# Two chunks of rows mixed on four quarters of the array, and a new order on ScalarE, in the heads stage

## The chip, the cores and the metric

One core of a Trainium2 chip. The metric is the device time of one execution of the program in microseconds, and the time of a kernel is the median of its runs. The kernel before took 24736.63 us (3 runs, 24732.04 to 24738.34). Engines: PE is TensorE (matmul), PEld its weight loads, DVE is VectorE, ACT is ScalarE, POOL is GpSimd, SP is SyncE, which issues the DMAs of layer 0.

## The reference

Two layers on x of shape (8, 128, 128, 128): 8 images of 128 channels and 128x128 pixels. Layer 0 adds to x a frequency branch and a spatial branch, layer 1 a state-space scan. The change is in one term of layer 0's frequency branch, `out_f`:

```
xf = jnp.fft.fft2(x)
qf = xf.reshape(b, HEADS, hd, h * w)            # 8 heads of 16 channels
qn = _l2norm_lastdim(qf)
attn_f = jnp.einsum('bhcn,bhdn->bhcd', qn, qn) * temp_f[None]
attn_f = jax.lax.complex(softmax(attn_f.real), softmax(attn_f.imag))
out_cplx = jnp.einsum('bhcd,bhdn->bhcn', attn_f, qf)
out_f = jnp.abs(jnp.fft.ifft2(out_cplx)).reshape(b, c, h, w)
...
fsa = _conv(jnp.concatenate([out_f, out_f_l], axis=1), projf_w)
```

A channel of `out_f` depends on the 16 channels of its own head alone, so the mix of channels is block diagonal: no weight joins the channels 0 to 63 with the channels 64 to 127.

## The kernel before

Layer 0 runs image by image (`image(b, more)`, one copy of it for each engine), layer 1 after all eight images. Each engine runs its own list of instructions in the order written; there is no planner, and semaphores (`count(...)`, waited for as `s_x.at(b, n)`: n of them in image b) are all that ties the engines together. The stages of an image: forward transform, Gram matrix and gates, inverse transform of the gated spectrum (the inverse stage, `inverse1`, `inverse2`, `zcopy`, `join`; its results are stored by SP as `gated`), **the heads stage**, the q/k convolutions, and the out stage (`chunk_loop` on SP, the last `pair_loop` on PE), which adds both branches and x.

The heads stage computes `out_f` in 32 chunks of 4 image rows (`NK = 32`), by `rows_loop`. For chunk n:

- ACT, `take_rows` (L1678): copies 4 rows of all channels out of the padded image into the one buffer `rowbuf`.
- PE, `turn` (L1407): 4 transposes into PSUM bank 0. DVE, `turned_rows` (L909): copies that to the one buffer `turned`.
- SP (L1184): loads the chunk's 512 KB of shift matrices into `kbuf`, two buffers.
- PE (L1432): 8 fp32 matmuls (16 records in the trace), real part to bank 1, imaginary part to bank 2. Called the shift here.
- ACT (L1705) and DVE (L922, L924, L926): copy both parts to `shifted` as fp16, each in a high and a low half. L924 needs ACT's copy. PE's next shift needs all of these and the next `turned`.
- PE, `mix` (L1414): 12 fp16 matmuls of 128x128 weights and 512 columns, one chunk behind the shift; real result to bank 3 or 5, imaginary to bank 4 or 6.
- ACT, `squares` (L1687): squares both into `sq2`. DVE, `add_squares` (L915, instruction L917): adds them. ACT, `root` (L1694): square root into `OF`, which lies in `region`.
- DVE (L688) also takes the statistics of 4 rows of the next image, if there is one.

ACT's order in a chunk is root of chunk n-3, `take_rows` of chunk n+1, copy of chunk n, squares of chunk n-2. DVE's is L922, L924, L926, `turned_rows` of chunk n+1 (L913), the addition for chunk n-2 (L917), the statistics. PE's is shift n, turn n+1, mix n-1.

After the last root SP stores `OF` to HBM as `heads` and then loads the kernels of the next stage over it. In the out stage SP loads for each of 32 chunks a piece of `gated`, one of `heads` (L1217, one DMA of 128 rows of 2 KB) and one of x; PE waits for the piece of `heads` (`sof`, L1581) before the second of the two fp32 matmuls that end a chunk. ACT's table of functions is loaded once for each change of function set; in an image the square root is needed in step 1 of the inverse stage, Exp in step 6 of it, and the square root again from the first `root` of the heads stage on.

Of the kernel before, what the change touches and what calls it, by code (L numbers as in the profile page):

```python
# [27 lines left out]
F16 = mybir.dt.float16  # L28
ALU = mybir.AluOpType
# [3 lines left out]
P = 128  # L33
# [99 lines left out]
def layer0(nc, B, x, table, shift_d, w, wts, y_d, of_d, hidden_d, x1, gn2):  # L133
# [3 lines left out]
    with ctx:  # L137
# [78 lines left out]
        shifted = [wk(1024 + 2048 * i, 1024).bitcast(F16).rearrange("p (c s n) -> p c s n", c=2, s=2) for i in range(2)]  # L216
# [387 lines left out]
        s_imh = count("s_shifted_imag_high", NK)  # L604
        s_o = count("s_heads_mixed", NK)
# [43 lines left out]
        def rows_loop(eng, body, peeled=1):  # L649
            for i in range(peeled):  # L650
                body(2 * i, 0)
                body(2 * i + 1, 1)
            with eng.Fori(peeled, NK // 2 - 1) as i:
                body(i * 2, 0)
                body(i * 2 + 1, 1)
            body(NK - 2, 0)
            body(NK - 1, 1)

# [17 lines left out]
        def _(dve):  # L676
# [52 lines left out]
            def image(b, more):  # L729
# [185 lines left out]
                def add_squares(kk):  # L915
                    dve.wait_ge(s_os.sem, s_os.at(b, 2 * kk + 2))
                    V.tensor_tensor(sq2[0], sq2[0], sq2[1], ALU.add).then_inc(s_oa.sem, 1)  # L917

                def body(kk, par):
                    dve.wait_ge(s_sh.sem, s_sh.at(b, kk + 1))  # L920
                    dve.wait_ge(s_o.sem, s_o.at(b, kk - 1))
                    V.tensor_scalar(shifted[par][:, 1, 0], bk[2][:, :], HSCALE, None, ALU.mult).then_inc(s_imh.sem, 1)  # L922
                    dve.wait_ge(s_shr.sem, s_shr.at(b, kk + 1))
                    V.scalar_tensor_tensor(shifted[par][:, 0, 1], bk[1][:, :], HSCALE, shifted[par][:, 0, 0], ALU.mult, ALU.subtract)  # L924
                    dve.wait_ge(s_imh.sem, s_imh.at(b, kk + 1))
                    V.scalar_tensor_tensor(shifted[par][:, 1, 1], bk[2][:, :], HSCALE, shifted[par][:, 1, 0], ALU.mult, ALU.subtract).then_inc(s_shi.sem, 1)  # L926
                    if not (isinstance(kk, int) and kk == NK - 1):
                        turned_rows(kk + 1)
                    if not (isinstance(kk, int) and kk < 2):
                        add_squares(kk - 2)  # L930
                    if more:
                        next_rows(b + 1, kk, par)

                turned_rows(0)
                rows_loop(dve, body)
                add_squares(NK - 2)
                add_squares(NK - 1)
# [200 lines left out]
        def _(sp):  # L1138
# [23 lines left out]
            def image(b, more):  # L1162
# [19 lines left out]
                def body(kk, par):  # L1182
                    sp.wait_ge(s_sh.sem, s_sh.at(b, kk - 1))
                    sp.dma_start(kbuf3[par], shift_d[:, rows4(kk * 4), :]).then_inc(s_kl[par], 16)  # L1184
                    if more:
                        next_rows(b + 1, kk, par)

                rows_loop(sp, body)
# [20 lines left out]
                def body(kk, par, vrow):  # L1209
# [7 lines left out]
                    sp.dma_start(of[par], of_d[0:1, :, bass.ds(kk * 512, 512)].rearrange("a c n -> (a c) n")).then_inc(sof[par], 16)  # L1217
# [25 lines left out]
        def _(pe):  # L1243
# [42 lines left out]
            def image(b, more):  # L1286
# [127 lines left out]
                def mix(kk, par):  # L1414
                    pe.wait_ge(s_shr.sem, s_shr.at(b, kk + 1))
                    pe.wait_ge(s_shi.sem, s_shi.at(b, kk + 1))

                    pe.wait_ge(s_os.sem, s_os.at(b, 2 * kk - 2))
                    o_re, o_im = bk[3 + 2 * par][:, :], bk[4 + 2 * par][:, :]
                    for o, terms in ((o_re, ((0, 0), (2, 1))), (o_im, ((0, 1), (1, 0)))):  # L1420
                        for n_, (w_, part) in enumerate(terms):
                            for wh, ph in ((0, 0), (0, 1), (1, 0)):
                                m = mm(o, mix16[:, w_, wh, :], shifted[par][:, part, ph, :], start=(n_ == 0 and wh == 0 and ph == 0), stop=(n_ == 1 and wh == 1))
                    m.then_inc(s_o.sem, 1)

                def body(kk, par):
                    first, last = (isinstance(kk, int) and kk == i for i in (0, NK - 1))
                    pe.wait_ge(s_trc.sem, s_trc.at(b, kk + 1))
                    pe.wait_ge(s_kl[par], b * (8 * NK) + (kk - par) * 8 + 16)
                    pe.wait_ge(s_shr.sem, s_shr.at(b, kk))  # L1430
                    pe.wait_ge(s_shi.sem, s_shi.at(b, kk))
                    for j in range(4):  # L1432
                        for s in range(2):
                            m = mm(bk[1 + s][:, j * P:(j + 1) * P], turned[:, j * P:(j + 1) * P], kbuf3[par][:, j, s * P:(s + 1) * P], start=True, stop=True)
                    m.then_inc(s_sh.sem, 1)
                    if not last:
                        turn(kk + 1)
                    if not first:
                        mix(kk - 1, 1 - par)
# [1043 lines left out]
```

## Time and profile before

| | |
|---|---|
| median of 3 runs | 24736.63 us |
| profiled execution | 24735.58 us, its span 24733.8 us |
| granted clock over the span | 0.958 |
| busy | PE 90%, PEld 53%, DVE 81%, ACT 53%, POOL 50% |
| table loads on ACT in layer 0 | 47 of 1283 ns |

The profile is of one execution. Times in it run from the first instruction. Layer 0 takes about the first 11,200 us. A row of a timeline gives the start in us, the duration, engine, line, operation, what is written and read, and in brackets how long the engine had been idle before it and what ended that. Consecutive instructions of one kind are one row (xN). Every ACT instruction has line L1603 and nearly every matmul L1245, which are helpers; what they are is read from what they write and read. Ends of matmuls are modelled.

### The profile page before, as it was taken

Reading aid. Unit: us, or ns where it says so; the run is one execution under the profiler, and the core shown is the slowest. Engines: PE = TensorE matmul, PEld = TensorE weight load, DVE = VectorE, ACT = ScalarE, POOL = GpSimd, SP = SyncE. Lnnn points to the kernel's source line nnn. Section 1 sums busy time; section 2 is a strip of 40 time slices with the busy share of each in tenths; the row PEclk is TensorE's granted clock in tenths of the full one; section 3 lists DMA queues with packets and bytes.
Section 4 is the critical chain, followed back from the end, with each engine's and each line's share of the span. In section 5 each row is a group of like instructions: output and inputs, shape, how many; then the busy total and the mean of one; then the engine's idle time right before and its main releaser. Section 6 shows DMA issues by size and latency. Waiting matters only on the chain.

```text
span 24733.8 us, 334228 instructions
## 1 busy us (share of the span) xinstructions
PE 22335.2 (90%) x109537; PEld 13126.4 (53%) x109537; DVE 20109.3 (81%) x24473; ACT 13210.5 (53%) x18807; POOL 12334.0 (50%) x4613
## 2 busy tenths in 40 slices
PE   5999999899999999998888888888888888888888
PEld 4777777786877777783333333333333333333333
DVE  4666667565666666578999999999999999999999
ACT  2223131423223231416777777777777777777776
POOL 0000000000000000007999999999999999999998
PEclk8999999999999999999999999999999999999999
DMA  3132221304031222214444444444444444444444
GB/s 104 37 93 70 82 82 49 115 29 127 17 107 47 85 79 78 72 44 168 167 174 183 166 193 169 166 190 169 166 193 165 193 166 167 188 169 169 190 167 163
DMA packets 866718, 3187.99 MB, mean 129 GB/s; under 512 B 68266, under 2 KB 340027, under 8 KB 579771
## 3 DMA queue, kind: packets, MB, share of 16 engines
q1 hardware_dynamic: 866234, 3181.78, 35.0%
q8 instruction: 276, 4.52, 0.1%
q14 instruction: 208, 1.70, 0.0%
HBM read 2885.04 MB, written 296.49 MB: 129 GB/s over the span
## 4 chain that ended last, share of the span: by engine, by line
PE 33%; DVE 9%; issue 6%; ACT 4%; DMA 2%; DVEq 0%; ACTq 0%; POOL 0%; SPq 0%; POOLq 0%
PE yp L2095 16%; PE pj L2051 8%; DVE hid L2318 4%; DVE hid L2324 3%; PE pj L2080 2%; PE pj L2110 2%; PE pj L2068 2%; PE pj L2059 2%; PE yp L2087 1%; ACT t L2177 1%; DMA img<-x 1%; DMA bc<-bc_rows 1%; DVE delta L2360 1%; ACT xn L2191 1%; ACT du L2225 1%
## 5 line engine op out<-in xcount | busy, mean ns | idle before, releaser
L2426 POOL TENSOR_TENSOR hid<-hid,bc 128x2048 f32<-128x2048 f32 x2048 | 7808.2, 3813 | 923.1 <-DVE carry L2332 920.3
L2095 PE MATMUL yp<-hid,ident 128*128 128x512 f32 x16384 | 7354.4, 598 | 434.6 <-POOL hid L2426 434.6
L2400 POOL TENSOR_SCALAR_AFFINE_SELECT ident<-ident 128x128 f32<-128x128 f32 x1 | 0.3, 292 | 11215.6 <-DVE ident L2285 11215.6
L2095 PEld LDWEIGHTS yp<-hid,ident 128*128 128x128 f32 x16384 | 3043.1, 189 | 4639.8 <-issue 3961.8
L2318 DVE TENSOR_TENSOR_SCAN hid<-da,carry,t 128x512 f32<-128x512 f32 x3968 | 4858.1, 1266 | 110.9 <-DVE carry L2332 5.6
L2324 DVE TENSOR_TENSOR_SCAN hid<-t,carry,hid 128x512 f32<-128x512 f32 x3968 | 4829.2, 1259 | 31.6 <-ACT t L2166 30.5
L2419 POOL TENSOR_TENSOR hid<-bc,du 128x1024 f32<-128x1024 f32 x2048 | 4092.7, 1998 | 199.6 <-PE yp L2095 172.6
L2166 ACT ACTIVATE t<-delta,v_a 128x512 f32<-128x512 f32 x4096 | 2659.5, 681 | 1571.9 <-DVE hid L2324 1568.8
L1245 PE MATMUL bk<-region 128*128 128x256 f16 (+2 forms) x30640 | 3379.3, 266 | 57.9 <-ACT region L1603 40.2
L2051 PE MATMUL pj<-xn,w_x 128*128 128x512 f32 x4096 | 2376.4, 734 | 1071.3 <-ACT xn L2191 1024.1
L1245 PE MATMUL bk<-work,region 128*128 128x256 f16 x27336 | 3175.6, 274 | 23.6 <-DVE region L1090 20.5
L1245 PEld LDWEIGHTS bk<-region 128*128 128x128 f16 (+2 forms) x30640 | 2830.4, 102 | 648.3 <-issue 184.1
L1245 PEld LDWEIGHTS bk<-work,region 128*128 128x128 f16 x27336 | 2657.5, 100 | 505.1 <-issue 67.2
L2177 ACT ACTIVATE t<-bc 128x1024 f32<-128x1024 f32 x2048 | 2097.2, 1024 | 1443.6 <-DVE hid L2318 1392.5
L2154 ACT ACTIVATE da<-delta,v_a 128x512 f32<-128x512 f32 x4096 | 2703.7, 707 | 0.3 <-DVE delta L2360 0.3
L2304 DVE TENSOR_TENSOR t<-t,du 128x1024 f32<-128x1024 f32 x2048 | 2479.7, 1211 | 257.6 <-ACT t L2177 257.6
L1603 ACT ACTIVATE work<-work 128x512 f32<-128x512 f32 (+3 forms) x656 | 696.2, 1061 | 3131.1 <-DVE work L961 1416.6
L2051 PEld LDWEIGHTS pj<-xn,w_x 128*128 128x128 f32 x4096 | 942.6, 237 | 2452.4 <-issue 2442.8
L972 DVE COPY work<-bk 128x512 f32<-128x512 f32 x640 | 442.6, 692 | 1767.7 <-PE bk L1245 1767.7
L1603 ACT ACTIVATE region<-work 128x512 f32 (+2 forms) x384 | 646.7, 1684 | 2187.3 <-DVE work L961 1572.1
L1603 ACT ACTIVATE work<-bk 128x512 f32<-128x512 f32 (+3 forms) x1768 | 948.0, 594 | 1122.3 <-PE bk L1245 1062.0
L1245 PE MATMUL bk<-work 128*128 128x128 f32 (+1 forms) x9216 | 1434.1, 314 | 49.0 <-DMA work<-in_shift_d 24.8
(290 smaller groups left out, 22363.7 us busy)
## 6 DMA issues: line engine op xcount, KB each, us to landing
bc<-bc_rows SPq DMA_DIRECT2D x1024, 2048.0 KB, 7.2
work<-in_shift_d SPq DMA_DIRECT2D x256, 512.0 KB, 3.8
work<-in_x SPq DMA_DIRECT2D x256, 256.0 KB, 2.7
work<-in_x SPq DMA_DIRECT2D x128, 512.0 KB, 5.3
xpad<-in_x SPq DMA_DIRECT2D x32, 2048.0 KB, 12.5
gated<-work SPq DMA_DIRECT2D x256, 256.0 KB, 2.4
region<-gated SPq DMA_DIRECT2D x256, 256.0 KB, 2.9
region<-heads SPq DMA_DIRECT2D x256, 256.0 KB, 3.1
```

The lines of the kernel that those rows point to most:

```text
L1245: mm = lambda *args, **kw: nc.tensor.matmul(*args, skip_group_check=True, **kw)
L1603: cp = lambda o, i, f=ACT.Copy, **kw: nc.scalar.activation(o, i, f, **kw)
L2051: m = nc.tensor.matmul(pj[h][:, :], w_x[:, t, h * P:(h + 1) * P], xn[:, t:t + CH], start=(t == 0), stop=(t == K4 - 1))
L2095: m = nc.tensor.matmul(yp[:, h, :], ident[:, :], hid[:, k % 4, n, :], start=False, stop=(g == G - 1 and n == 3), skip_group_check=True)
L2154: m = nc.scalar.activation(da[:, k % 2, j, :], delta[:, q, h, :], ACT.Exp, scale=v_a[:, h, 4 * g + j:4 * g + j + 1])
L2166: m = nc.scalar.activation(t1[:, j, :], delta[:, q, h, :], ACT.Exp, scale=v_a[:, h, 4 * g + 2 + j:4 * g + 3 + j])
L2177: nc.scalar.activation(t0[:, :, :], bc[:, g, 0, 0:2, :], ACT.Copy).then_inc(s_t0.sem, 1)
L2304: nc.vector.tensor_tensor(t0[:, :, :], t0[:, :, :], du[:, q, h, :].unsqueeze(1).broadcast_to([P, 2, CH]), ALU.mult).then_inc(s_m.sem, 1)
L2318: m = nc.vector.tensor_tensor_scan(hid[:, k % 4, j, :], da[:, k % 2, j, :], t0[:, j, :], first(j), ALU.mult, ALU.add)
L2324: m = nc.vector.tensor_tensor_scan(o, t1[:, j - 2, :], o, first(j), ALU.mult, ALU.add)
L2419: nc.gpsimd.tensor_tensor(hid[:, k % 4, 2:4, :], bc[:, g, 0, 2:4, :], du[:, q, h, :].unsqueeze(1).broadcast_to([P, 2, CH]), ALU.mult).then ...
L2426: nc.gpsimd.tensor_tensor(hid[:, k % 4, :, :], hid[:, k % 4, :, :], bc[:, g, 1, :, :], ALU.mult).then_inc(s_hc.sem, 1)
```

## The change

The heads stage now takes two chunks at a time, a pair m of 16: the chunk of rows m and the one 16 chunks further down (`place`). Turn, shift and the copies stay as they were, one chunk after the other (chunk n = 2m + blk).

- The mix of a pair uses the two 64x64 blocks on the diagonal of the weights. For each term it issues four matmuls of 64 rows and 64 columns: channel half r on array rows 64r to 64r+63, chunk blk on array columns 64blk to 64blk+63. The results of channel half r go to bank 3+2o+r, o = 0 for the real part and 1 for the imaginary part. In the place of 12 matmuls a chunk there are 24. The real part is mixed behind the shift of the first chunk of the next pair, the imaginary part behind that of the second.
- ACT's order in a chunk is now the copy of chunk n, `take_rows` of chunk n+2, `root(m-2, blk)`, `squares(m-1, blk)`.
- DVE adds the squares of a pair, both halves, in the first chunk of a pair alone.
- ACT runs one square root on a column of ones behind Exp in step 6 of the inverse stage, on data that nothing reads.
- `shifted` and `sq2` have four buffers; one `shifted` lies where the last results of the inverse stage lay, so ACT and DVE wait in chunk 3 for their stores.
- `OF` has another layout: a partition holds both channel halves' values for one of the two chunks. The out stage's load of `heads` is therefore four DMAs of 64 rows, each row in four pieces of 256 bytes.

The diff, cut to its core:

```
-        sq2 = [wk(2048 + 512 * i, 512) for i in range(2)]
+        sq2 = [wk(o, 512) for o in (2048, 2560, 10624, 11136)]
-        OF = region[:, 0:HW].rearrange("p (a h) -> p a h", h=P)
+        OF = region[:, 0:HW].rearrange("p (r a h) -> p r a h", r=2, h=64)
+        place = lambda m, blk: m + NM * blk          # NM = NK // 2
...
 DVE
+                def add_squares(m):
+                    for r in range(2):
+                        dve.wait_ge(s_os.sem, s_os.at(b, 4 * m + 3 + r))
+                        V.tensor_tensor(sq2[2 + r], sq2[r], sq2[2 + r], ALU.add).then_inc(s_oa.sem, 1)
+                def body(m, mp):
+                    for blk in range(2):
+                        n_ = 2 * m + blk
...
+                        if not (isinstance(n_, int) and n_ == NK - 1):
+                            turned_rows(n_ + 1)
+                        if blk == 0 and not (isinstance(m, int) and m < 2):
+                            add_squares(m - 2)
+                        if more:
+                            next_rows(b + 1, n_, blk)
 SP, out stage
-                    sp.dma_start(of[par], of_d[0:1, :, bass.ds(kk * 512, 512)].rearrange("a c n -> (a c) n")).then_inc(sof[par], 16)
+                    for r in range(2):
+                        for blk in range(2):
+                            part = of[par].rearrange("p (a h w) -> p a h w", a=4, h=2)[64 * r:64 * r + 64, :, blk, :]
+                            sp.dma_start(part, of_d[0:1, 64 * blk:64 * blk + 64, bass.ds(kk * 256 + r * 8192, 256)].rearrange("a c (j w) -> (a c) j w", w=64)).then_inc(sof[par], 16)
 PE
+                def mix(m, mp, o):
+                    if o == 0:
+                        pe.wait_ge(s_shr.sem, s_shr.at(b, 2 * m + 2))
+                        pe.wait_ge(s_shi.sem, s_shi.at(b, 2 * m + 2))
+                    pe.wait_ge(s_os.sem, s_os.at(b, 4 * m - 2 + 2 * o))
+                    for n_, (w_, part) in enumerate((((0, 0), (2, 1)), ((0, 1), (1, 0)))[o]):
+                        for wh, ph in ((0, 0), (0, 1), (1, 0)):
+                            for r in range(2):
+                                rows_ = slice(64 * r, 64 * r + 64)
+                                for blk in range(2):
+                                    x_ = mm(bk[3 + 2 * o + r][64 * blk:64 * blk + 64, :], mix16[rows_, w_, wh, rows_], shifted[2 * mp + blk][rows_, part, ph, :], ...)
+                    x_.then_inc(s_o.sem, 1)
+                def body(m, mp):
+                    for blk in range(2):
...
+                        if not (isinstance(m, int) and m == 0):
+                            mix(m - 1, 1 - mp, blk)
 ACT
                         small_act(VL["f_max"], sq[0], sq[1], ACT.Exp, bias=col(15), accum_out=col(16))
+                        cp(col(30), k["ones"][:, 0:1], ACT.Sqrt)
+                def squares(m, o):
+                    act.wait_ge(s_o.sem, s_o.at(b, 2 * m + 1 + o))
+                    if o == 0:
+                        act.wait_ge(s_oa.sem, s_oa.at(b, 2 * m))
+                    else:
+                        act.wait_ge(s_of.sem, s_of.at(b, 2 * m))
+                    for r in range(2):
+                        cp(sq2[2 * o + r], bk[3 + 2 * o + r][:, :], ACT.Square, ...).then_inc(s_os.sem, 1)
+                def root(m, r):
+                    act.wait_ge(s_oa.sem, s_oa.at(b, 2 * m + r + 1))
+                    cp(OF[:, r, :, bass.ds(m * 4, 4)], sq2[2 + r].rearrange("p (j a) -> p a j", j=4), ACT.Sqrt).then_inc(s_of.sem, 1)
+                def body(m, mp):
+                    for blk in range(2):
+                        n_ = 2 * m + blk
...
+                        cp(shifted[2 * mp + blk][:, 0, 0], bk[1][:, :], scale=HSCALE).then_inc(s_shr.sem, 1)
+                        if not (isinstance(m, int) and m == NM - 1):
+                            take_rows(n_ + 2, place(m + 1, blk))
+                        if not (isinstance(m, int) and m < 2):
+                            root(m - 2, blk)
+                        if not (isinstance(m, int) and m == 0):
+                            squares(m - 1, blk)
...
+                root(NM - 2, 0)
+                squares(NM - 1, 0)
+                root(NM - 2, 1)
+                squares(NM - 1, 1)
+                root(NM - 1, 0)
+                root(NM - 1, 1)
```

## Rows read from the trace of the kernel before

**Rows 1.** Busy us by engine (instructions), clock, DMA share, GB/s; heads stage, second image.
```profile
1900.00:1950.00 50.00, 48.79 (x318) 34.33 (x317) 37.00 (x60) 31.25 (x51) 0.00 (x0) 1.00 0.54 157
```
**Rows 2.** Who waited for whom, us 1900 to 2000: us in total, times, longest.
```profile
ACT region L1603 <- DVE work L917: 35.2, 21, 1.7
DVE work L922 <- PE bk L1245: 27.0, 20, 1.6
```
**Rows 3.** Timeline of two chunks of the heads stage, second image.
```profile
1941.38 1.57 ACT L1603 ACTIVATE work<-bk 128x512 f16<-128x512 f32 x3 [0.44 <-PE bk L1245]
...
1941.40 0.69 DVE L922 TENSOR_SCALAR work<-bk 128x512 f16<-128x512 f32 x1 [1.63 <-PE bk L1245]
...
1942.01 0.69 DVE L924 SCALAR_TENSOR_TENSOR work<-bk,work 128x512 f16<-128x512 f32 x1
...
1943.22 0.68 DVE L913 COPY work<-bk 128x512 f32<-128x512 f32 x1
...
1943.95 1.90 PEld L1245 LDWEIGHTS bk<-work 128*128 128x128 f32 x16 [0.19 <-DVE work L913]
...
1944.63 1.11 ACT L1603 ACTIVATE region<-work 128x512 f32 x1 [1.67 <-DVE work L917]
...
1945.65 0.62 ACT L1603 ACTIVATE work<-xpad 128x512 f32 x1
...
1946.17 0.69 DVE L922 TENSOR_SCALAR work<-bk 128x512 f16<-128x512 f32 x1 [1.07 <-PE bk L1245]
...
1946.32 0.66 PE L1411 MATMUL bk<-ctab,work 128*128 128x128 f32 x4 [0.28 <-ACT work L1603]
...
1946.81 4.54 PE L1245 MATMUL bk<-work 128*128 128x512 f16 x28
...
1951.52 0.69 DVE L922 TENSOR_SCALAR work<-bk 128x512 f16<-128x512 f32 x1 [1.64 <-PE bk L1245]
```
**Rows 4.** Matmuls by shape (rows*columns), layer 0: busy us, mean ns; idle before.
```profile
L1245 PE MATMUL bk<-work 128*128 128x512 f16 x3072 | 703.9, 379 | 0.0
...
L1245 PE MATMUL bk<-region,work 128*128 128x512 f32 x956 | 452.3, 594 | 6.6 <-DMA region<-heads 5.5 <-DMA region<-gated 1.0
...
L1245 PE MATMUL bk<-work,ctab 64*128 64x512 f32 x1024 | 244.8, 596 | 12.3 <-ACT work L1603 12.1
...
L1245 PE MATMUL bk<-xpad,w1t 128*8 128x512 f32 x512 | 65.6, 594 | 0.0
```
**Rows 5.** As rows 1, at the start of the heads stage.
```profile
1880.00:1890.00 10.00, 7.83 (x43) 6.30 (x44) 5.83 (x10) 1.78 (x4) 0.00 (x0) 0.83 0.43 131
```
**Rows 6.** Timeline at the end of the heads stage: last L922 and last root.
```profile
2037.10 0.69 DVE L922 TENSOR_SCALAR work<-bk 128x512 f16<-128x512 f32 x1 [1.09 <-PE bk L1245]
...
2045.67 1.08 ACT L1603 ACTIVATE region<-work 128x512 f32<-128x512 f32 x1 [0.76 <-DVE work L917]
```
**Rows 7.** Timeline of the inverse stage around Exp, second image.
```profile
1837.71 1.28 ACT L1603 ACT_TABLE_LOAD   x1
...
1839.40 1.79 ACT L1603 ACTIVATE work<-bk 128x256 f32<-128x256 f32 x4
...
1840.61 2.06 PE L1245 MATMUL bk<-ctab,region 64*128 64x128 f32 x32 [0.61 <-DVE work L860]
```
**Rows 8.** Timeline of the out stage, second image: loads, and PE's last matmuls of a chunk.
```profile
1461.05 0.33 SPq L1217 DMA_DIRECT2D region<-heads  x1
...
1461.57 0.33 SPq L1218 DMA_DIRECT2D region<-in_x  x1
...
1465.27 0.19 PEld L1245 LDWEIGHTS bk<-region,work 128*128 128x128 f32 x1 [0.24 <-issue]
```
**Rows 9.** DMA issues of the page: KB each, median us to landing.
```profile
gated<-work SPq DMA_DIRECT2D x256, 256.0 KB, 2.4
region<-heads SPq DMA_DIRECT2D x256, 256.0 KB, 3.1
```
**Rows 10.** As rows 1, in the gate stage of the second image.
```profile
1790.00:1800.00 10.00, 5.63 (x16) 2.25 (x14) 8.03 (x5) 7.41 (x11) 0.00 (x0) 1.00 0.00 1
```

More of the change, by code:

```diff
@@ L657, in rows_loop, with heads_loop @@
             body(NK - 1, 1)
+        NM = NK // 2
+        place = lambda m, blk: m + NM * blk
+        def heads_loop(eng, body):
+            body(0, 0)
+            body(1, 1)
+            with eng.Fori(1, NM // 2 - 1) as i:
+                body(i * 2, 0)
+                body(i * 2 + 1, 1)
+            body(NM - 2, 0)
+            body(NM - 1, 1)
         def pair_loop(eng, body):
@@ L1412, in turn @@
                     m.then_inc(s_tr.sem, 1)
[L1414 to L1439, printed above, removed]
+                def mix(m, mp, o):
[3 more added lines that the diff above has]
+                    pe.wait_ge(s_os.sem, s_os.at(b, 4 * m - 2 + 2 * o))
+                    pe.sem_inc(s_mix.sem, 1)
+                    for n_, (w_, part) in enumerate((((0, 0), (2, 1)), ((0, 1), (1, 0)))[o]):
[3 more added lines that the diff above has]
+                                for blk in range(2):
+                                    x_ = mm(bk[3 + 2 * o + r][64 * blk:64 * blk + 64, :], mix16[rows_, w_, wh, rows_], shifted[2 * mp + blk][rows_, part, ph, :], start=(n_ == 0 and wh == 0 and ph == 0), stop=(n_ == 1 and wh == 1))
+                    x_.then_inc(s_o.sem, 1)
@@ new lines, in body @@
+                def body(m, mp):
+                    for blk in range(2):
+                        n_ = 2 * m + blk
+                        pe.wait_ge(s_trc.sem, s_trc.at(b, n_ + 1))
+                        pe.wait_ge(s_kl[blk], b * (8 * NK) + m * 16 + 16)
+                        pe.wait_ge(s_shr.sem, s_shr.at(b, n_))
+                        pe.wait_ge(s_shi.sem, s_shi.at(b, n_))
+                        for j in range(4):
+                            for s in range(2):
+                                x_ = mm(bk[1 + s][:, j * P:(j + 1) * P], turned[:, j * P:(j + 1) * P], kbuf3[blk][:, j, s * P:(s + 1) * P], start=True, stop=True)
+                        x_.then_inc(s_sh.sem, 1)
+                        if not (isinstance(n_, int) and n_ == NK - 1):
+                            turn(n_ + 1)
+                        if not (isinstance(m, int) and m == 0):
+                            mix(m - 1, 1 - mp, blk)
@@ L1441, in image @@
                 pe.wait_ge(s_abs.sem, s_abs.at(b, NK))
                 turn(0)
[L1443 to L1444 removed]
+                heads_loop(pe, body)
+                mix(NM - 1, 1, 0)
+                mix(NM - 1, 1, 1)
                 pe.wait_ge(s_os.sem, s_os.at(b, 2 * NK))
@@ L1685, in image @@
                 act.wait_ge(s_xn.sem, s_xn.at(b, 4))
-                def squares(kk, par):
-                    act.wait_ge(s_o.sem, s_o.at(b, kk + 1))
-                    act.wait_ge(s_of.sem, s_of.at(b, kk))
-                    act.wait_ge(s_oa.sem, s_oa.at(b, kk))
-                    for s in range(2):
-                        cp(sq2[s], bk[3 + 2 * par + s][:, :], ACT.Square, scale=1.0 / (HSCALE * HWEIGHT)).then_inc(s_os.sem, 1)
-                def root(kk):
-                    act.wait_ge(s_oa.sem, s_oa.at(b, kk + 1))
-                    cp(OF[:, :, bass.ds(kk * 4, 4)], sq2[0].rearrange("p (j a) -> p a j", j=4), ACT.Sqrt).then_inc(s_of.sem, 1)
@@ L1709, in image @@
-                take_rows(0)
-                rows_loop(act, body, 2)
-                root(NK - 3)
-                for kk in range(NK - 2, NK):
-                    squares(kk, kk % 2)
-                    root(kk)
+                def squares(m, o):
[5 more added lines that the diff above has]
+                    for r in range(2):
+                        cp(sq2[2 * o + r], bk[3 + 2 * o + r][:, :], ACT.Square, scale=1.0 / (HSCALE * HWEIGHT)).then_inc(s_os.sem, 1)
@@ L1716, in points_high @@
+                take_rows(0, place(0, 0))
+                take_rows(1, place(0, 1))
+                heads_loop(act, body)
+                root(NM - 2, 0)
[4 more added lines that the diff above has]
+                root(NM - 1, 1)
                 def points_high(ready, high, j, buf, tiles=slice(0, 4)):
```

76 lines of the change are left out of this document (33 added, 43 removed).

## The prediction

> **What bounds the kernel now.** The change touches the heads stage of layer 0, two instructions' worth of the inverse stage, and one load of the out stage. The heads stage is 32 chunks an image, 256 in all. I read its busy shares first: in 50 us PE is busy for 48.79, DVE for 37.00, ACT for 31.25, at full clock [rows 1]. Read alone that says "PE bounds, so less PE work is less time". The view of waits qualifies it: DVE waits for PE's shift, and ACT's root waits for DVE's addition L917, 21 times for 35.2 us [rows 2]. So I went to the timeline and followed one round [rows 3]. From L922 to L922 it is 4.77 us in one chunk (1941.40 to 1946.17) and 5.35 in the next (to 1951.52), 10.12 a pair. Two loops explain it.
>
> Loop one, through DVE. L922, L924, L926 and L913 are one row on DVE: L913 starts 1.82 after L922 and ends at 2.50. PE's weight load for the next shift starts 0.05 later, at 1943.95, with DVE's L913 named as what it waited for; the next L922 comes 2.22 after that. 2.50 + 0.05 + 2.22 = 4.77. This loop holds no mix.
>
> Loop two, through ACT: root (1944.63, after 1.67 of waiting for L917), then `take_rows` (1945.65 to 1946.27), then the turn, which PE had waited 0.28 for, then mix and shift (4.54 for 28 matmuls) [rows 3]. It makes the long chunk. PE's own work is 2.59 of mix + 1.95 of shift + 0.44 of turn = 4.98 if nothing overlapped, so PE is full, but just behind it stands loop one at 4.77, which the change leaves as it is.
>
> **The mix.** 703.9 us for 256 groups of 12 matmuls are 2.75 a group; less one matmul's 0.379, 11 steps of 0.2155, so 12 cost 2.59 [rows 4]. Now a chunk has 24 on quarters. No row shows both halves of the rows and of the columns used at once, so I bound it: one after the other, 24 x 0.2155 = 5.17; four at a time, 6 x 0.2155 = 1.29. Near rows, all of 512 columns in fp32: the full array takes 452.3 / 956 = 0.473 us a matmul, 64 rows 244.8 / 1024 = 0.239, eight columns 65.6 / 512 = 0.128 [rows 4], that is 2.0 and 3.7 times as many in the same time. I take 1.29. PE then has 1.95 + 0.44 + 1.29 = 3.7 us in a chunk of 4.77 and waits about 1 us for L913. Anything up to about 2.3 a chunk for the mix is hidden by that wait, so two at a time (2.59) would nearly do as well, and a switch between quarters and the whole array has the same cover. The removed 1.30 x 256 = 333 us of PE work therefore buys only what loop two cost.
>
> **ACT's and DVE's order.** `take_rows` is no longer behind root, and it fetches a row that is needed a chunk later: loop two is gone. What is late next? In the first chunk of a pair DVE still adds behind L913, so the root still starts 3.23 after L922 (1941.40 to 1944.63). The next ACT instruction starts 1.02 later (1944.63 to 1945.65), at 4.25: the two squares, 0.485 apart (three such instructions take 1.57, one 0.60) [rows 3]. ACT is free at 5.22. But the second chunk's shift has ended, and its copy could have begun, at 4.77. Queued behind the waiting root on ACT is thus the copy that DVE's L924 waits for: it ends at 5.82 in the place of 5.37. L924 starts now just as the copy ends (1942.01, and 1941.38 + 0.60), so L924, L926, L913 and the next shift come 0.46 later. In the second chunk root and squares find their inputs ready and ACT is free by about 3.6. A pair costs 4.77 + 4.77 + 0.46 = 10.00 against 10.12. Bounds for the 0.46: 0 (ACT never late) and 0.9 (a further square's time). DVE's sum stays the same, and its second addition ends before its statistics in the slack of 0.4.
>
> Per image: 13 full pairs with roots at -0.12 are -1.6; the pair without roots (m = 1) has no late copy, 9.54 against 10.12, -0.6. Together -2.2.
>
> **Start of the stage.** The clock is 0.83 there on the mean, while PE waits between the first shifts [rows 5]. The first mix, which came behind the second shift, now comes behind the third, so PE idles more and the third shift may run at 1.2 instead of 2.4 GHz for a part: 0 to 1.95 (a shift's length again), I take +1.0.
>
> **End of the stage.** From the last L922 to the last root's end it is 2045.67 + 1.08 - 2037.10 = 9.65 [rows 6]. Now, from that L922: late copy to 0.95, root to 2.06, squares of the imaginary parts (they wait for that root's end) to 3.2, root at 3.7, squares of the last pair 4.7 to 5.7, root to 6.8, squares to 7.9, the additions beside them, the last two roots 8.4 to 10.5. +0.8. SP's store of the heads and PE's next stage wait for it. Bounds 0 and 2.
>
> **The square root behind Exp.** It brings a table load into the inverse stage, 1.28, and an instruction of some 0.2 (Exp on 128 columns with its read-out takes 0.40). After Exp today the four copies start at once (1839.40) and PE had waited 0.61 for DVE, which waited for them [rows 7]: no slack is left there, so I cost it at +1.5 (bounds 0 and 1.9). The load that it replaces, before the first root, lay in the wait for L917 and bought nothing back.
>
> The row shows 1.28 for a load, then Exp at once (1837.71 + 1.28, and 0.40 for Exp, is 1839.39). The Trainium skill, "ScalarE: Activation LUTs", section "What ACT_TABLE_LOAD costs", adds about 1.38 us of drain to each switch, 2.66 in all; by it this term would be 2.9 and the total 11 us longer. The trace disagrees here, and I keep the row.
>
> **The out stage.** Each of 256 chunks now issues four DMAs for `heads` where there was one, on SP, 0.52 apart (1461.05 to 1461.57) [rows 8], so the load of x behind them is 1.6 later, which DVE needs much later. The fourth is issued at 1462.61. 256 KB in pieces of 512 bytes (`gated`) land in 2.4, today's load in 3.1 [rows 9]: so it lands between 1465.0 and 1465.7. PE loads the weights of the matmul that waits for it at 1465.27, and could bear some 0.3 of lateness, as that matmul starts later than its weights. I take 2.4, since the pieces are small and the load is a quarter: no stall. At 3.1 the stall would be up to 0.4, 0.4 x 256 = 100 us.
>
> The Trainium skill, "DMA: Bandwidth & Descriptors", section "Specifications", says that transfers under 512 bytes miss line rate, since the engine reads, modifies and writes. Pieces of 256 bytes fall under that, and no row shows one; it speaks for the slower rival below.
>
> **Sum.** Per image -2.2 + 1.0 + 0.8 + 1.5 = +1.1, eight images +9, and 0 in the out stage. The profiled execution has 24735.6 (span 24733.8 and 1.8 around it), 1.0 below the median of 24736.6. 24736.6 + 9 = 24746.
>
> **The rivals.**
> *Late heads (slower).* Mechanism: PE in the out stage waits for the fourth piece of `heads`. It decides from 2.9 us between its issue and its landing. Against it: 2.4 for `gated`; today PE's matmuls there waited only 5.5 us in all for `heads` [rows 4]. For it: four times the instructions on SP, eight times the pieces. With a landing at 3.6, 0.7 x 256 = +180: 24925. Chance 0.12.
> *PE was the bound.* If loop one shrank with the mix: -1.30 x 256 = -333, 24413. For it: 48.79 of 50 busy. Against: DVE's row of four and the shift, 4.77, contain no mix. Chance 0.03.
> *ACT is never late.* If the copy came in time and start and end cost nothing, 13 x -0.58 - 0.6 = -8.1 an image, -65: 24672. Against: the root's wait for an addition that comes 3.1 after L922. Chance 0.05.
> *The quarters take turns.* 1.95 + 0.44 + 5.17 = 7.56 a chunk, +2.5 x 240 = +600: 25340. Against: rows 4. That the change doesn't do what it says is this one. Chance 0.03.
> *The clock falls.* PE would idle about 1.2 in 5 us. In the gate stage it was busy for 5.63 of 10 at 1.00 [rows 10], which speaks against it. If it fell to 1.2 GHz, each shift takes 1.95 more: +490, 25230. Chance 0.03.
>
> **How the numbers follow.** 0.2% is 49 us, about what a measurement of this kernel can tell from no change. The forecast, 24746, has 0.74, its own range 24705 to 24790 (an error of 5 us an image on either side); all of that is within 0.2%. Faster: 0.03 + 0.05. Slower: 0.12 + 0.03 + 0.03. The range for 8 times in 10 takes in the forecast, part of the never-late case and the smaller prices of the late heads: 24690 to 24820.
>
> **What would show it.** Right: L922 to L922 alternates 4.8 and 5.2, PE's idle before the shift ends at L913, the root waits for an addition, the quarters of a group start together and 24 take about 1.3, the table load stands behind Exp. Wrong: chunks under 4.6 (loop one misread), no late copy, shifts of twice the length (clock), or PE waiting for `heads` in the out stage.

## The result, and the profile after

The changed kernel takes 24814.4 us (median of 8 runs, 24800.9 to 24821.7), the kernel before 24737.4 in as many: a ratio of 1.0030, 95% interval 1.0021 to 1.0039. It is slower by 77 us. 24814 lies in the range of the prediction (24690 to 24820), but outside the forecast's own range (24705 to 24790), and the forecast said "within 0.2%". So the terms have to be accounted for one by one. The two profiled executions differ by 81.2 us in span (24815.0 against 24733.8). Read off between the same instructions of each stage, summed over eight images:

| stage, from and to | predicted | measured |
|---|---|---|
| forward: last matmul of an out stage to the first of the inverse stage | 0 | +22.5 |
| inverse: to the first L922 (now L942) | +12 | +12.7 |
| heads: first to last L922 | -9.6 | +14.8 |
| end of heads: to SP's first store | +6.4 | +4.1 |
| q/k convolutions | 0 | -3.8 |
| out stage: first to last of its fp32 matmuls | 0 | +30.7 |
| layer 1 | 0 | +0.2 |

Part of such a difference is scatter from one profile to the next: over the runs below, q/k convolutions came out between -11.1 and +3.5 and layer 1 between -3.0 and +7.3.

Line numbers have moved: L922, L924, L926, L913 and L917 of before are L942, L944, L946, L926 and L931 of after; ACT's helper is L1632, PE's L1269.

The heads stage of the second image again, 50 us; columns as in [rows 1]:

```profile
1913.00:1963.00 50.00, 37.84 (x428) 28.19 (x428) 36.34 (x59) 29.44 (x48) 0.00 (x0) 1.00 0.50 151
```

PE is busy for 37.84 where it was busy for 48.79 [rows 1], at full clock, and DVE did no more in 50 us than before. The relief of PE came; the time did not follow. The timeline of a pair shows why (columns as in [rows 3]):

```profile
1949.28 0.68 DVE L926 COPY work<-bk 128x512 f32<-128x512 f32 x1
...
1950.01 1.86 PEld L1269 LDWEIGHTS bk<-work 128*128 128x128 f32 x16 [1.35 <-DVE work L926]
1950.01 2.05 PE L1269 MATMUL bk<-work 128*128 128x128 f32 x16 [0.86 <-DVE work L926]
...
1950.68 1.12 ACT L1632 ACTIVATE region<-work 128x512 f32 x1 [2.09 <-DVE work L931]
...
1951.71 1.55 ACT L1632 ACTIVATE work<-bk 128x512 f32<-128x512 f32 x3
...
1952.10 0.69 DVE L942 TENSOR_SCALAR work<-bk 128x512 f16<-128x512 f32 x1 [0.34 <-PE bk L1269]
...
1952.43 1.49 PE L1269 MATMUL bk<-work 64*64 64x512 f16 x24
...
1953.29 0.69 DVE L944 SCALAR_TENSOR_TENSOR work<-bk,work 128x512 f16<-128x512 f32 x1 [0.50 <-ACT work L1632]
...
1954.50 0.68 DVE L926 COPY work<-bk 128x512 f32<-128x512 f32 x1
...
1955.54 1.86 PEld L1269 LDWEIGHTS bk<-work 128*128 128x128 f32 x16 [2.10 <-issue]
1955.57 2.02 PE L1269 MATMUL bk<-work 128*128 128x128 f32 x16 [1.65 <-DVE work L926]
...
1957.77 0.69 DVE L942 TENSOR_SCALAR work<-bk 128x512 f16<-128x512 f32 x1 [1.99 <-PE bk L1269]
```

Three things are to be seen. The 24 small matmuls take 1.49 and lie in PE's wait (0.86 and 1.65 us before a shift). In the second chunk of a pair L944 starts 1.19 behind L942 and waits for ACT, whose copy is the third instruction of the x3 row, behind the root and two squares: 0.58 late against the usual 0.61. And the first weight load of the next shift starts 0.36 after L926 has ended (1955.18 to 1955.54), where in the other chunk it starts 0.05 after (1949.96 to 1950.01); its idle time has no releaser ("issue"). The trace has two register instructions and a semaphore wait of PE's sequencer in that gap, at 1955.22, 1955.36 and 1955.46. From L942 to L942 it is 5.67, after 4.63 in the chunk before, 10.30 a pair where the kernel before had 10.12.

In the inverse stage, around Exp, second image ([rows 7]):

```profile
1852.53 1.28 ACT L1632 ACT_TABLE_LOAD   x1
...
1853.82 0.40 ACT L1632 ACTIVATE work<-work,small 128x128 f32<-128x128 f32 x1
...
1854.33 1.28 ACT L1632 ACT_TABLE_LOAD   x1
1855.63 0.20 ACT L1632 ACTIVATE small<-ctab 128x1 f32<-128x1 f32 x1
1855.74 1.61 ACT L1632 ACTIVATE work<-bk 128x256 f32<-128x256 f32 x4
...
1856.94 1.27 PE L1269 MATMUL bk<-ctab,region 64*128 64x128 f32 x18 [2.12 <-DVE work L873]
```

The second load and the root take 1.41 between the read-out and the four copies, and PE waits 2.12 for DVE, 1.51 more than the 0.61 of before.

The out stage's loads ([rows 8], which are of the first image, not the second): the four of a chunk inside the loop, then the last chunk of the first image, with the first loads of the next image behind it; SP, after:

```profile
1291.11 2.98 SPq L1241 DMA_DIRECT2D region<-heads  x4
...
1637.00 0.38 SPq L1237 DMA_DIRECT2D region<-gated  x1
1637.43 2.60 SPq L1241 DMA_DIRECT2D region<-heads  x4
1640.21 0.46 SPq L1242 DMA_DIRECT2D region<-in_x  x1
1640.90 4.67 SPq L1167 DMA_DIRECT2D work<-in_x  x4
```

Inside the loop the four issues take 2.98, some 0.80 from one to the next, and not 1.9. In the last chunk they take 2.60: each is as long as before (0.6), but the two register instructions ahead of each, which work out its addresses, are not there. The load that comes last lands as fast as assumed, by the median of the page of after ([rows 9]):

```profile
region<-heads SPq DMA_DIRECT2D x1024, 64.0 KB, 2.4
```

Who waited for it, and for the next image's x, in layer 0 (us in total, times, longest), after:

```profile
PEld bk L1269 <- DMA region<-heads: 161.3, 240, 2.2
PE bk L1269 <- DMA work<-in_x: 27.1, 7, 4.4
```

The same of before:

```profile
PEld bk L1245 <- DMA region<-heads: 11.3, 7, 1.8
...
PE bk L1245 <- DMA work<-in_x: 14.5, 7, 2.4
```

PE's weight load now waits in front of 240 of 256 chunks. Most of that wait lies beside PE's running matmuls, and the out stage is 3.8 us an image longer, 0.12 a chunk.

### The profile page after: what moved, and what is told of

Its sections match the earlier page's. It is cut to its first block, busy times and chain, and to the rows that moved or that the text cites. A ratio compares the mean times of both kernels' runs of the same rounds, so it can differ in the third digit from the quotient of the medians.

```text
span 24815.0 us, 342475 instructions
## 1 busy us (share of the span) xinstructions
PE 22112.9 (89%) x112609; PEld 12985.5 (52%) x112609; DVE 20112.6 (81%) x24473; ACT 13204.9 (53%) x18815; POOL 12334.9 (50%) x4613
## 4 chain that ended last, share of the span: by engine, by line
PE 34%; DVE 9%; issue 6%; ACT 4%; DMA 1%; DVEq 0%; ACTq 0%; POOL 0%; SPq 0%; POOLq 0%
PE yp L2135 16%; PE pj L2091 8%; DVE hid L2358 4%; DVE hid L2364 3%; PE pj L2120 2%; PE pj L2150 2%; PE pj L2108 2%; PE pj L2099 2%; PE yp L2127 2%; ACT t L2217 1%; DMA bc<-bc_rows 1%; DVE delta L2400 1%; ACT xn L2231 1%; ACT du L2265 1%; DMA img<-x 1%
## 5 line engine op out<-in xcount | busy, mean ns | idle before, releaser
L1269 PE MATMUL bk<-region 128*128 128x256 f16 (+2 forms) x30640 | 3378.7, 266 | 60.9 <-ACT region L1632 43.3
L1269 PE MATMUL bk<-work,region 128*128 128x256 f16 x27336 | 3168.0, 274 | 23.6 <-DVE region L1110 20.5
L1269 PEld LDWEIGHTS bk<-region 128*128 128x128 f16 (+2 forms) x30640 | 2830.2, 102 | 651.1 <-issue 183.2
L1269 PEld LDWEIGHTS bk<-work,region 128*128 128x128 f16 x27336 | 2653.2, 99 | 501.9 <-issue 67.2
L1632 ACT ACTIVATE work<-work 128x512 f32<-128x512 f32 (+3 forms) x656 | 696.1, 1061 | 3143.4 <-DVE work L981 1434.7
L1632 ACT ACTIVATE region<-work 128x512 f32 (+2 forms) x384 | 646.1, 1684 | 2045.2 <-DVE work L981 1580.8
L1632 ACT ACTIVATE work<-bk 128x512 f32<-128x512 f32 (+3 forms) x1768 | 957.4, 592 | 1318.2 <-PE bk L1269 1243.1
L1269 PE MATMUL bk<-work 128*128 128x128 f32 (+1 forms) x12288 | 1182.7, 334 | 352.1 <-DVE work L926 306.8
```

The costliest lines, as they stand in the source:

```text
L1269: mm = lambda *args, **kw: nc.tensor.matmul(*args, skip_group_check=True, **kw)
L1632: cp = lambda o, i, f=ACT.Copy, **kw: nc.scalar.activation(o, i, f, **kw)
```

## The experiments

Every time is a median; the kernel before, run beside them, had 24738.6 (experiments 1 to 4), 24739.3 (5 to 8) and 24741.7 (9 to 11). What an edit gives is told against the 24814.4 of the changed kernel. In the recorded expectations e5, e6 and e7 are names of kernels: e5_mended is experiment 7 here, e6_turned_ahead is 8, e7_before_rows_first is 6. Interval means the time from L942 to L942 inside the loop of the second image.

**1. One load of heads.** The chunk's values come in another order.

```
-   four sp.dma_start(part, ...) of 64 rows, 4 pieces of 256 bytes
+   sp.dma_start(of[par], of_d[0:1, :, bass.ds(kk * 512, 512)]...)
```

> The changed kernel with one thing undone: the heads piece of an out chunk comes in one load of 128 rows of 2 KB instead of four loads in 256-byte pieces. The pieces of out_f then lie in another order, so the values of out_f are added at other places. Theory (late fourth load): in the changed kernel SP issues the four loads 0.8 us apart, not 0.52, so the fourth lands just when PE wants it, and the next image's first load of x stands 2.3 us later in SP's queue. Undone, the out stage (first to last of its fp32 matmuls) goes from 373.5 to 370 us an image (-28 us in all), PE no longer waits 0.67 us in front of 240 chunks for heads, and the wait for x behind the out stage falls from 4.2 to 2.3 (7 images, about -15): 24770 us, 24760 to 24780. Rival (the out stage is longer for another reason, such as what the clock or the transposed layout does): 24814, nothing moves.

24765.2. The out stage falls by 39.7 us to 9.0 below the kernel before (why below was not looked into), and the forward stage from +22.5 to +3.1. PE's wait for x:

```profile
PE bk L1266 <- DMA work<-in_x: 16.3, 7, 2.8
```

So the loads of heads made the loss of the out stage, and the longer wait for x in a stage that the change does not touch. How much of the forward stage's 19.4 is theirs is taken up below.

**2. No early square root.**

```
-                        cp(col(30), k["ones"][:, 0:1], ACT.Sqrt)
```

> The changed kernel without the square root behind Exp in the inverse stage. Theory: its table load and the instruction cost 1.5 us an image there; without it the load falls in front of the first root of the heads stage, on ACT in the first chunk of pair 2, where ACT's next copy is already late, so that pair gets 1.3 longer: net -0.2 an image, 24812 us (24800 to 24820). Rival (the load is hidden in the heads stage as it was before the change): -1.5 an image, -12: 24802. Rival (a switch of tables also costs the drain, about 2.7): -2.9 + 2.7, no different from the first in sum, but then the inverse stage is 2.9 shorter.

24946.9: all three theories missed it, by 135 us or more. Groups of ACT's table loads (times, busy us, mean ns, idle before), after; the kernel before has 48 over layer 0 too, where the table of its profile counts 47:

```profile
L1632 ACT ACT_TABLE_LOAD x48 | 61.6, 1283 | 0.8
```

And without the early root:

```profile
L1632 ACT ACT_TABLE_LOAD x136 | 174.5, 1283 | 191.8 <-DVE work L931 101.3 <-PE bk L1269 89.8
```

Its timeline:

```profile
1978.12 1.28 ACT L1632 ACT_TABLE_LOAD   x1 [1.80 <-PE bk L1269]
...
1979.41 0.60 ACT L1632 ACTIVATE work<-bk 128x512 f16<-128x512 f32 x1
...
1980.04 0.69 DVE L944 SCALAR_TENSOR_TENSOR work<-bk,work 128x512 f16<-128x512 f32 x1 [1.20 <-ACT work L1632]
...
1982.64 1.28 ACT L1632 ACT_TABLE_LOAD   x1 [2.11 <-DVE work L931]
```

48 - 8 + 96 = 136: eight loads are gone and two are added in each of six passes of ACT's loop, eight images. The loop's body now loads one table in front of its first copy and another in front of its root, and intervals of 5.92 to 8.48 appear. In the last the shift itself runs slowly, at a granted clock of 0.54 over it. So the early root does not save one load: it makes ACT enter the loop with the table that the loop keeps.

**3. Additions first.**

```
+                        if blk == 0 and ...: add_squares(m - 2)   # ahead of the wait for the shift
                         dve.wait_ge(s_sh.sem, s_sh.at(b, n_ + 1))
...
-                        if blk == 0 and ...: add_squares(m - 2)   # behind turned_rows
```

> The changed kernel with DVE's two additions of a pair put ahead of its first chunk's L942, into the time in which DVE waits for the shift, instead of behind the copy of the turned rows. Theory (late copy on ACT): the root finds its sum ready, ACT's second copy of a pair comes in time, L944 starts 0.61 behind L942 in both chunks, and the long interval between two L942 falls from 5.67 to 5.1 us: 13 pairs x 0.58 x 8 images = -60: 24754 us (24735 to 24765). Rival (the long chunk is made by PE's sequencer at the top of its loop or by PE itself): 5.67 stays, 24814. Rival (the additions are now in DVE's way, since the squares are not ready): intervals of the other chunk rise to above 5, time over 24814.

24745.9, 69 us less, and the long interval is 5.10. In its second chunk of a pair L944 and L946 are here L946 and L948:

```profile
1944.10 1.07 ACT L1632 ACTIVATE region<-work 128x512 f32 x1
...
1947.71 0.60 ACT L1632 ACTIVATE work<-bk 128x512 f16<-128x512 f32 x1 [1.57 <-PE bk L1269]
1947.71 0.69 DVE L944 TENSOR_SCALAR work<-bk 128x512 f16<-128x512 f32 x1 [1.54 <-PE bk L1269]
1948.34 0.69 DVE L946 SCALAR_TENSOR_TENSOR work<-bk,work 128x512 f16<-128x512 f32 x1
```

The root waits for nothing, the copy starts with DVE's first, and the second follows at 0.63. In the profiled executions 58.9 us of the gain lie between the first and the last L942, as 13 pairs of 0.57 in eight images would give (59). The late copy is shown, with its price.

**4. The wait for the turned rows last.** The order of PE's four waits before a shift:

```
-  s_trc, s_kl, s_shr, s_shi
+  s_kl, s_shr, s_shi, s_trc
```

> The changed kernel with PE's four waits in front of a shift in another order: the turned rows, which come last, are waited for last and not first. Theory (register work behind the wait): at the top of its loop body PE's sequencer works out the values for the other three waits only after the first is met, 0.36 us between the end of the turned copy and the first weight load (0.05 in the second chunk of a pair). With the new order this is done before: the long interval between two L942 falls from 5.67 to 5.3 in the 12 pairs of the loop, 12 x 0.36 x 8 = -35: 24780 us (24770 to 24795). Rival (the 0.36 is the landing of the shift matrices or the array's switch from quarters to full tiles): 24814, nothing moves.

24779.9, 34 us less; the long interval is 5.31, and the short one 4.70, 0.07 more than it was. Of the gain 27.9 us lie in the heads stage of the profiled executions.

```profile
1939.80 0.68 DVE L926 COPY work<-bk 128x512 f32<-128x512 f32 x1
...
1940.60 1.86 PEld L1269 LDWEIGHTS bk<-work 128*128 128x128 f32 x16 [1.41 <-issue]
```

From the end of L926 to the weight load it is 0.12 at the top of the loop instead of 0.36. Only the order of the waits differs, so it was the work on their values behind the first of them: the register instructions that stand behind that wait in the changed kernel are gone from the gap.

**5. The mix twice.**

```
-  for n_, (w_, part) in enumerate(terms):
+  for again, n_, (w_, part) in [(q, *e) for q in range(2) for e in enumerate(terms)]:
```

> The changed kernel with every mix done twice, the second time over the first (48 small matmuls instead of 24 behind each shift, the same result). Theory (the mix lies in PE's wait for L926, which is 0.86 in one chunk and 1.65 in the other): another 1.3 us is hidden in the long chunk and exceeds the cover by about 0.4 in the short one: 0.4 x 15 x 8 = +50: 24864 us (24840 to 24890). Rival (the mix is on the path): +1.3 x 31 x 8 = +320: 25135. Rival (small matmuls take turns in part, or the squares wait longer): between the two.

24841.9, 27 more, none of it from the pairs: they take 4.99 + 5.31 = 10.30, as without. The short interval rose by 0.36 as expected; the long one lost it, since L944 starts 0.83 behind L942 there and not 1.19: ACT's queue of root and squares is as before, and the chunk that waits for it begins later. The mix is off the path; 24 more matmuls cost only at the stage's start and end.

**6. The old kernel, rows first.** In the kernel before, `take_rows(kk + 1)` goes ahead of `root(kk - 3)` on ACT.

> The kernel before with ACT's order alone changed: take_rows of the next chunk ahead of the root of three chunks ago; the mix stays on the full array, 12 matmuls a chunk. Theory (loop two makes the long chunk, and PE's 4.98 stands just behind): the 5.35 falls to about 5.0 and the 4.77 rises to it, a pair 9.96 instead of 10.12: -0.16 x 15 x 8 = -20: 24718 us (24700 to 24730). So most of what ACT's order can give is only had with the shorter mix. Rival (loop one alone, PE's instructions overlap): 9.54 a pair, -70: 24668. Rival (PE's own work is all that bounds): no change, 24738.

24713.2 (ratio 0.9991, 0.9982 to 1.0000), intervals 4.77 and 5.10 or 5.36. Loop two's relief alone is worth 26 us with the mix as it was, 15.8 of them in the heads stage of the profiled executions.

**7. Four mends together.**

```
+  additions first; s_trc waited for last
-  cp(col(30), ..., ACT.Sqrt) behind Exp
+  cp(col(30), ..., ACT.Sqrt) behind take_rows(1, ...)
-  four loads of heads
+  for blk: sp.dma_start(of[par][:, 256*blk:256*blk+256], of_d[0:1, 64*blk:64*blk+64, :].rearrange("a c (r n) -> r (a c) n", r=2)[...])
```

> The changed kernel with four edits together: DVE's additions first, PE's wait for the turned rows last, the heads piece in two loads of 128 rows of 1 KB (PE then reads it in two matmuls of 256 columns instead of one of 512), and the early square root moved from the inverse stage to behind the first two take_rows of the heads stage. Theory: the parts add up, since they lie in different stages or in different terms of the same loop. From 24814: additions -68 and wait order -34 as measured alone; two loads issued 0.8 apart instead of four, -40 of the -49 of one load; table load in ACT's wait for the first shift, -12: 24660 us (24640 to 24690), both intervals of a pair at 4.65 to 4.75. Rival (the 0.58 and the 0.36 of the long chunk hide each other in part): 24690 to 24720. Rival (moving the square root makes loads in the loop, as leaving it out did): over 24790.

25607.0. Outside the out stage the parts added up: the heads stage is 68.7 us shorter than in the kernel before, that is 83.5 shorter than in the changed one (3 and 4 had given 58.9 and 27.9), the inverse stage -1.7; the intervals are 4.70 and 4.80, a little over the expected 4.65 to 4.75. But the out stage is 941 us longer, to the end of its last fp32 matmul. While such a load runs (columns as in [rows 1]) and over all chunks:

```profile
2743.90:2746.40 2.50, 0.00 (x0) 0.00 (x0) 0.00 (x0) 0.00 (x0) 0.00 (x0) 0.79 0.14 48
...
PEld bk L1267 <- DMA region<-heads: 747.3, 217, 6.0
```

The load moves 48 GB/s at a DMA share of 0.14, about two of 16 engines, and everything waits. Its outermost count was 2.

**8. Turned rows ahead.** To 7 it adds a second buffer for them, filled one chunk earlier:

```
-  turned = wk(512, 512)
+  turned = [wk(512, 512), region[:, 16640:17152]]
   ACT take_rows(n_ + 3), PE turn(n_ + 2), DVE turned_rows(n_ + 2) in chunk n_
```

> As e5_mended, and the turned rows one chunk further ahead: a second buffer for them in a part of region that is free in this stage, so that a shift waits for the copies of the chunk before (L942, L944, L946), but no longer for the copy of its own turned rows (L926), which DVE makes behind them for the chunk after. Theory (loop one is the bound, 2.50 + 0.05 + 2.1): it loses the 0.68 of L926, 4.65 goes to 4.0 to 4.3 a chunk; DVE's own work is then (1.82 + 0.68 + 0.69 + 0.68) = 3.9, PE's 3.7. 0.35 to 0.65 x 30 intervals x 8 = -85 to -155 from e5: 24520 to 24580. Rival (PE, ACT or the loads of the shift matrices already stand at 4.65): as e5.

25482.0, 125 less than 7, with the same bad load. Intervals 4.21 and 4.41.

**9. Pieces of 1 KB.** The changed kernel, four loads kept, each `of_d[..., 256 columns]` to 256 columns of a row in one piece.

> The changed kernel with its four loads of heads kept, but each row in one piece of 1 KB instead of four of 256 bytes; PE then reads the chunk in two matmuls of 256 columns. Theory (what makes the loads late is that SP takes longer to issue many pieces: 0.60 us busy and 0.80 from one to the next, against 0.33 and 0.52 for one load of 2 KB rows): with 64 pieces in place of 256 the issues come 0.52 to 0.6 apart, the fourth lands 0.6 to 0.8 earlier, PE does not wait for it, the out stage falls by 2.5 to 3.5 us an image and the wait for x behind it by 0.7: 24814 - 24 - 5 = 24785 us (24770 to 24795). Rival (each load costs 0.8 on SP whatever its pieces, from the addresses worked out for it): nothing moves, 24814. Rival (the two matmuls of 256 columns cost PE more than one of 512): +10 to +30 on either.

24785.5. SP in an out chunk:

```profile
2656.82 2.45 SPq L1241 DMA_DIRECT2D region<-heads  x4
```

2.45 for four instead of 2.98, 0.66 apart, 0.47 busy each: between the theory's 0.52 to 0.6 and the rival's 0.80. The out stage falls by 29.0 us to 1.7 above before, which is all of the gain of 28.9. Two signs of the theory did not come: PE's weight load still waits 138 times for `heads` (49.9 us in all), and PE still waits for x (23.7 us). The forward stage is +17.7.

**10. Two loads, rows outermost.** As 8, with each load one channel half, 64 rows of two pieces of 1 KB:

```
+  for r: sp.dma_start(of[par][64*r:64*r+64, :].rearrange("p (h n) -> p h n", h=2), of_d[0:1, :, bass.ds(kk*256 + r*8192, 256)].rearrange("a (h c) n -> (a c) h n", h=2))
```

> As e6_turned_ahead, with the two loads of heads cut the other way: each load is one channel half, 64 rows of two pieces of 1 KB, so its outermost count is 64 and not 2. Theory (in e5 and e6 the outermost count of 2 put each load on two of the 16 DMA engines: the DMA share was 0.1 while it ran, and PE waited 5 us a chunk): the out stage goes from +113 us an image back to within 3 of the kernel before, the rest stays as in e6: 25482 - 8 x 113 = 24578, less some 20 for the queue of x: 24560 us (24535 to 24600), below the kernel before by 0.6 to 0.8%. Rival (pieces of 1 KB or PE's two matmuls make it slow): over 24800.

24549.0, ratio to the kernel before 0.9922 (0.9908 to 0.9935): the version that beats both. The out stage is 6.6 us shorter than before, so 7's loss came with the way its two loads were cut. That their outermost count of 2 was the reason fits two of 16 engines at work; no run changes it alone. The heads stage of 10:

```profile
1870.00:1920.00 50.00, 44.72 (x511) 32.88 (x500) 43.42 (x71) 36.33 (x58) 0.00 (x0) 1.00 0.63 184
...
1905.77 2.05 PE L1268 MATMUL bk<-work 128*128 128x128 f32 x16 [0.37 <-DVE work L948]
```

The shift waits 0.37 for the last copy of the shifted parts, no longer for the turned rows; PE and DVE are both near 9 tenths.

**11. The same step in the old kernel.** Two buffers of turned rows and `take_rows` first, with the full-array mix.

> The kernel before, its mix on the full array, with the same step as e6 made in it: a second buffer for the turned rows, which are made two chunks ahead, and take_rows ahead of the root. Theory (with the full-array mix PE's own 4.98 us a chunk stand right behind loop one): a chunk cannot fall under 4.95, a pair 9.9 to 9.96 against 9.87 to 10.1 in e7: 24700 to 24720 us, no more than e7_before_rows_first. So the quarters of the array buy their time only once loop one is cut. Rival (PE's instructions overlap more than summed, or loop one was all): pairs of 8.6 as in e6, -170: 24565.

24670.5 (0.9970, 0.9959 to 0.9982), intervals 4.77 and 4.85, 9.62 a pair: 30 us better than the lowest I expected.

```profile
1912.00:1962.00 50.00, 50.00 (x332) 35.80 (x331) 38.74 (x63) 33.80 (x54) 0.00 (x0) 1.00 0.57 164
```

Now PE is busy all the time: its own work is 4.81 a chunk, not the 4.98 that I had summed. With PE full, only less work for PE gets below that, as the shorter mix gives in 10.

## Why the prediction was right or wrong

That 24814 lies in the wide range is luck in part. The range made room for late heads at a small price, and that came (30.7 us); but it made none for the 22.5 of the forward stage and the 24.4 by which the heads stage was missed. (Its inner range, up to 24790, was meant to be within 0.2%, and goes to 0.22%.)

**Loop one as the bound: right.** The mix took 1.49 for 24 matmuls ([rows 4] had given 1.29 for the steps alone), PE waits for the turned copy, the clock stays at 1.00, and taking the copy out of the loop shortens it (8 and 10). "PE was the bound", "the quarters take turns", "the clock falls" and "ACT is never late" did not happen in the changed kernel. PE's own work of before was 4.81 a chunk, and not the 4.98 that the prediction summed (11).

**The pair: 10.00 predicted, 10.30 measured.** Three terms. The short chunk is 4.63 and not 4.77: the first weight load to L942 is 2.09 where [rows 3] had 2.22; that 4.77 held something of a busy PE is likely, since with a longer mix it rises to 4.99 (5), but not shown. The late copy is 0.58 and not 0.46 (experiment 3: 5.67 to 5.10). And 0.36 instead of 0.05 between the copied rows and the weight load, 0.31 too little, was not in the sum at all (experiment 4): I had taken 0.05 from a chunk in which the sequencer was ahead, and did not ask what it still has to do when PE is the one that waits. 10.00 - 0.14 + 0.12 + 0.31 = 10.29. Twelve pairs of eight images at 0.30 are 29 us, more than the 24 by which the heads stage was missed. Read off the trace, the 24 intervals of these pairs are 15.6 us longer than before in eight images, where -11.5 was forecast. The start of the stage cost less than forecast: the first four intervals are 0.9 longer in eight images, where the +1.0 for the slow third shift and the -0.6 of the pair without roots make +3.2.

**The end and the square root: right in size.** +0.5 and +1.6 an image against 0.8 and 1.5; the inverse stage gives back its 12.7 when the root is moved into ACT's wait for the first shift (-1.7 in 7, -0.5 in 10). The Trainium skill, "ScalarE: Activation LUTs", section "What ACT_TABLE_LOAD costs", whose 2.66 I set aside, is not borne out by the row of after either: 1854.33 to 1855.63 is 1.30 from the load's start to the next activation, and the load starts 0.02 after the instruction ahead of it has ended. Wrong was what I wrote of the load "that it replaces": experiment 2 shows that the alternative is not one hidden load.

**The out stage, predicted 0: the step that failed is the spacing of SP's issues.** I took 0.52 from rows with one load [rows 8] for four loads of another shape, whose spacing is 0.80: the fourth is issued 2.4 and not 1.56 after the first. The landing of 2.4 came as I took it, but by luck: the 2.4 of [rows 9] is that of a store (`gated<-work`), and the load of the same size, `region<-gated`, has 2.9 on the same page. So the rival "late heads" came true in its mechanism, at a price of 31 us and not 180, and not by the condition that I gave it (a landing over 2.9). Against my use of the Trainium skill, "DMA: Bandwidth & Descriptors", section "Specifications", for this rival: loads of 64 KB landed in 2.4 in pieces of 256 bytes and in 2.3 in pieces of 1 KB (experiment 9), so no run here shows that the small pieces were late by themselves by more than a tenth.

**The forward stage: not in the sum.** I moved the load of x in a chunk by 1.6 and found it unimportant, but did not follow the queue past the last chunk: SP's first loads of the next image stand behind the same four issues, and PE waits for them 12.6 us more in all. This wait follows the loads: 23.0 to 28.2 us in the six kernels with four loads of heads a chunk, 11.5 to 16.8 in the seven with one or two. After it PE's first matmuls run at the lower clock, 3.46 to 3.78 us for 16 where before has 2.05, at all seven changes of image; the stretch after, and then of before:

```profile
1648.00:1651.00 3.00, 2.93 (x14) 2.94 (x15) 1.91 (x4) 0.00 (x0) 0.00 (x0) 0.52 0.38 114
```

```profile
1634.00:1637.00 3.00, 2.05 (x16) 1.86 (x16) 2.86 (x6) 0.00 (x0) 0.00 (x0) 1.00 0.71 204
```

Not all of that is lost, for PE of before waits for DVE behind these 16 matmuls, 1.89 us in the image shown. From the end of an out stage to the first matmul of the forward transform it is 7.5 us longer than before, summed over the seven changes of image; with one load of heads 0.1 shorter (1), with four of larger pieces 5.1 longer (9). So 7.5 of the 22.5 can be laid to the loads. Of the rest 3.4 lie in the first image, ahead of any of them, and where the other 11.6 come from is open: in experiment 4, with the same loads, the stage was +8.8, and in 11, with the loads of before, +10.0, so some 10 us of it vary from one profile to the next.

## What to carry to other kernels

Relief of an engine pays only down to the next loop: find that loop first, as here the turned copy, and cut it too (10 against 11: 121 us, 115 of them in the heads stage, which PE fills with the full mix; 10 has three of 7's edits besides). When an engine that was full begins to wait, the work of its sequencer behind the wait comes to light, so wait last for what comes last. When one load becomes several, follow the queue to its end, into the next stage, and take the spacing of the issues from a row of the same shape or bound it.

## What was not expected of the hardware

SP's issues were 0.52 apart for one load of 128 rows of 2 KB, 0.66 for 64 rows of 1 KB, 0.80 for 64 rows of four 256-byte pieces and about 0.83 for 64 rows of two 1 KB pieces; some 0.18 of each lies between two issues, in the register work for the addresses, and the rest is the issue itself: 0.33, 0.47, 0.60 and 0.60 to 0.64. What sets that was not settled; the number of pieces alone does not. A load whose outermost count was 2 ran at 48 GB/s, and PE waited up to 6.0 us for it; the same bytes with 64 outermost landed in 2.9. A function's table that differs between the entry of a loop and its body cost two loads of 1.28 in every pass.
